# Expert tiles of a mixture-of-experts kernel taken two at a time on TensorE

## The diff under test

The tiles go by batches: (0), then (1, 2), (3, 4), ... (77, 78), 40 in all. In batch n PE turns the rows of both tiles of batch n + 1, turns h of both tiles of batch n - 1, does gate and up of both tiles of batch n, then down of both tiles of batch n - 1. `down` follows its `gate_up` by one batch instead of by three steps, and the pulled-ahead tail is gone. ACT and DVE get the same order by twos. On POOL a gather's due step is rounded up to an even one and waits for `gate_up` of tile i + 1; a store in an odd step i below 64 waits for `gate_up(i + 1)` as well. No arithmetic, buffer or DMA is added or removed.

```diff
+        BATCHES = [(0,)] + [(i, i + 1) for i in range(1, NTILE, 2)]
...
# POOL
-                due.setdefault(max(n * (NTILE - 16) // rest, -1 if had is None else had + 3), []).append(gathered + n)
+                at = max(n * (NTILE - 16) // rest, -1 if had is None else had + 3)
+                due.setdefault(at + at % 2, []).append(gathered + n)
             for i in range(NTILE + 3):
                 if i >= 3:
+                    if i % 2 and i < FULL:
+                        pool.wait_ge(gu_in_psum, i + 2)
                     scatter_out(i - 3)
                 for n in due.get(i, ()):
-                    pool.wait_ge(gu_in_psum, i + 1)
+                    pool.wait_ge(gu_in_psum, i + 2)
                     gather(n)
# ACT, for each batch: now = this one, before = the last one
+                for i in before:
+                    turn(i)
+                word = None
+                for i in now:
+                    if i == now[0]:
+                        word = place_down(i, 1, 3 if len(now) == 2 else 2)
                     gate(i)
+                    if i == now[0]:
+                        place_down(i, 3 if len(now) == 2 else 2, PER, word)
+                        word = place_down(now[1], 1, 2) if len(now) == 2 else None
+                    else:
+                        place_down(i, 2, PER, word)
+                for i in before:
+                    weigh(i)
# DVE
+            for n in range(1, NBATCH):
+                first, second = BATCHES[n]
+                next_ = BATCHES[n + 1] if n + 1 < NBATCH else None
...
+                if next_:
+                    evacuate(next_[0])
+                    tile = place_gate_up(next_[0], 1, PER - 1)
+                    evacuate(next_[1])
+                    place_gate_up(next_[0], PER - 1, PER, tile)
+                multiply(first)
+                if next_:
+                    tile = place_gate_up(next_[1], 1, PER - 1)
+                multiply(second)
+                if next_:
+                    place_gate_up(next_[1], PER - 1, PER, tile)
+                if first > 1:
+                    pick(first)
+                pick(second)
# PE
+            for n in range(NBATCH + 1):
+                now = BATCHES[n] if n < NBATCH else ()
+                before = BATCHES[n - 1] if n else ()
+                for i in BATCHES[n + 1] if n + 1 < NBATCH else ():
+                    turn_rows(i)
+                for i in before:
+                    turn_h(i)
+                for i in now:
                     gate_up(i)
-                    gate_up(i + 1)
-                if 2 <= i < NTILE + 2:
-                    turn_h(i - 2)
-                if i < NTILE - 2:
-                    gate_up(i)
-                if i >= 3:
-                    down(i - 3)
+                for i in before:
+                    down(i)
```

More of the change, by code:

```diff
@@ L583, in group_loaded @@
             return xs_loaded[xs_at(q * LG)[0] // LG], 16 * (n if q * LG < NXS + NXT else LG + n)
+        BATCHES = [(0,)] + [(i, i + 1) for i in range(1, NTILE, 2)]
+        NBATCH = len(BATCHES)
+        assert BATCHES[-1][-1] == NTILE - 1
         def ring_at(tile, h):
@@ L1122, in gate @@
                 nc.scalar.activation(hg[:, i % 2, :], p_gu[i % 2][:, 0:F], ACT.Silu).then_inc(silu_ready, 1)
-            for i in range(NTILE + 3):
-                if i == NTILE - 2:
-                    gate(i)
-                    gate(i + 1)
-                if 2 <= i < NTILE + 2:
-                    turn(i - 2)
-                if i < NTILE:
-                    tile = place_down(i, 1, 2)
-                    if i < NTILE - 2:
-                        gate(i)
-                    place_down(i, 2, PER, tile)
-                if i >= 3:
-                    weigh(i - 3)
+            for n in range(NBATCH + 1):
[7 more added lines that the diff above has]
+                        word = place_down(i, 1, 3 if len(now) == 2 else 2)
+                    gate(i)
+                    if i == now[0]:
[5 more added lines that the diff above has]
+                    weigh(i)
         @block.vector
@@ L1752, in early, with multiply @@
                 summed[c] = len(summed) + 1
[L1754 to L1765, removed]
+            def multiply(i):
                 dve.wait_ge(silu_ready, i + 1)
@@ L1770, in _, with pick @@
                     .then_inc(h_ready, 1)
-                if i + 2 < NTILE:
-                    place_gate_up(i + 2, PER - 1, PER, tile)
+            def pick(i):
+                if i // LG < NGRP - 1 or i % LG == 0:
+                    for part in range(2) if i // LG == NGRP - 1 else (i % LG,):
+                        pick_choice(i // LG, part)
+            evacuate(0)
+            pick(0)
+            evacuate(1)
+            evacuate(2)
+            pick(1)
+            place_gate_up(2, 1, PER)
+            multiply(0)
+            for n in range(1, NBATCH):
+                first, second = BATCHES[n]
+                next_ = BATCHES[n + 1] if n + 1 < NBATCH else None
+                if second == NXS:
+                    plane_ends()
+                if next_:
[12 more added lines that the diff above has]
+                pick(second)
             dve.wait_ge(early_loaded, 16 * 2 * NCH)
@@ L2105, in _ @@
             turn_rows(0)
[L2106 to L2110, removed]
-                    gate_up(i)
-                    gate_up(i + 1)
-                if 2 <= i < NTILE + 2:
-                    turn_h(i - 2)
-                if i < NTILE - 2:
-                    gate_up(i)
-                if i >= 3:
-                    down(i - 3)
+            for n in range(NBATCH + 1):
+                now = BATCHES[n] if n < NBATCH else ()
+                before = BATCHES[n - 1] if n else ()
+                for i in BATCHES[n + 1] if n + 1 < NBATCH else ():
[3 more added lines that the diff above has]
+                for i in now:
+                    gate_up(i)
+                for i in before:
+                    down(i)
             pe.wait_ge(early_loaded, 16 * 2 * NCH)
```

## The program it belongs to

```
weights, sel = top_k(softmax(x @ gate_w.T), 4)       # 2048 tokens, 60 experts
for each expert e:
    gu = x @ w13[e].T                                # 256 -> 2 x 176
    h = silu(gu[:, :176]) * gu[:, 176:]
    acc += cw[:, e] * (h @ w2[e].T)                  # 176 -> 256
```

## The kernel as it stood

| | us |
|---|---|
| median of 3 runs | 744.95 |
| lowest and highest of them | 742.39 and 745.54 |
| the profiled execution's own time | 742.18 |
| its span, first to last instruction | 740.4 |
| mean granted TensorE clock | 0.982 |

### Profiler output for the unedited kernel

One profiled execution on the slowest core, in us unless ns is written; L12 is line 12 of the kernel. 1 busy time (PEld: TensorE's weight loads), 2 busy tenths in 40 slices (PEclk: granted clock), 3 DMA queues, 4 the chain that ended last, 5 costly groups with the idle time before them and its releaser, 6 DMA issues.

```text
span 740.4 us, 18079 instructions
## 1 busy us (share of the span) xinstructions
PE 691.3 (93%) x5691; PEld 356.5 (48%) x5691; DVE 439.5 (59%) x1215; ACT 496.3 (67%) x847; POOL 324.3 (44%) x400
## 2 busy tenths in 40 slices
PE   8789999999999999997899999899988997898996
PEld 6623333434434343445687787344444443444442
DVE  6864543556634564527777535666655665666768
ACT  3677888788898888872222322676766776677883
POOL 4652434243322265337104644556454554545333
PEclk9989999999999999999879999999999999999999
DMA  5000000000022000039201322266665666667678
GB/s 186 2 1 1 1 1 1 1 1 30 30 73 74 30 30 1 30 93 201 29 29 4 91 61 65 82 209 211 194 197 173 199 213 203 202 206 207 197 263 277
DMA packets 43021, 75.90 MB, mean 103 GB/s; under 512 B 7944, under 2 KB 23756, under 8 KB 42932
## 3 DMA queue, kind: packets, MB, share of 16 engines
q1 hardware_dynamic: 33556, 53.81, 24.4%
q0 software_dynamic: 9376, 20.97, 9.6%
HBM read 58.07 MB, written 16.67 MB: 101 GB/s over the span
## 4 chain that ended last, share of the span: by engine, by line
PE 77%; DVE 11%; issue 4%; another core or an unknown queue 3%; SPq 2%; ACT 1%; DVEq 1%; DMA 1%; ACTq 0%
PE p_o L1898 17%; PE p_gu L2076 14%; PE p_s L1886 11%; PE p_y L2099 8%; PE p_xs L2060 3%; PE p_hT L2086 2%; PE bench L1817 2%; PE p_d L2000 2%; PE bench L1804 2%; PE p_d L2001 1%; PE p_d L2002 1%; PE bench L1912 1%; PE bench L1934 1%; PE bench L1950 1%
## 5 line engine op out<-in xcount | busy, mean ns | idle before, releaser
L1059 ACT ACTIVATE probs<-p_s 128x1024 f32<-128x1024 f32 x256 | 243.6, 1034 | 47.1 <-PE p_s L1886 45.5
L1681 DVE COPY placed<-ring 128x704 f32 x237 | 121.1, 538 | 48.2 <-SPq L681 29.8
L964 ACT ACTIVATE placed<-ring 88x512 f32 x237 | 140.2, 627 | 12.0 <-PE p_d L2002 9.1
L1898 PE MATMUL p_o<-probs,vext 128*32 128x512 f32 x1024 | 137.9, 612 | 0.5 <-issue 0.3
L944 POOL DMA_INDIRECT expert_out<-ys,goes_to x79 | 86.3, 1092 | 116.5 <-ACT ys L964 108.7
L2076 PE MATMUL p_gu<-placed,xsT 128*32 128x352 f32 x948 | 122.0, 469 | 4.0 <-issue 3.8
L2076 PE MATMUL p_gu<-ring,xsT 128*32 x316 | 112.1, 469 | 9.6 <-issue 4.9
L1886 PE MATMUL p_s<-qst,kst 64*128 64x512 f32 x512 | 95.6, 450 | 3.3 <-DVE kst L1491 1.6
L861 POOL DMA_INDIRECT members<-place,slot x48 | 47.3, 986 | 99.5 <-PE p_o L1898 83.6
L2099 PE MATMUL p_y<-placed,hT 88*32 88x256 f32 x948 | 87.6, 382 | 0.1
L915 POOL DMA_INDIRECT xs_low<-x_rows,choice_i x64 | 64.8, 1012 | 44.9 <-issue 20.0
(11 more groups left out here) (299 smaller groups left out, 1207.7 us busy)
## 6 DMA issues: line engine op xcount, KB each, us to landing
ring<-in_w_dram SPq DMA_DIRECT2D x60, 352.0 KB
ring<-in_w_dram SPq DMA_DIRECT2D x60, 176.0 KB
plane<-expert_out SPq DMA_DIRECT2D x10, 512.0 KB
x_rows<-rows SPq DMA_DIRECT2D x4, 520.0 KB, 3.4
x2T_kept<-xt SPq DMA_DIRECT2D x3, 512.0 KB, 2.9
x2r<-x2T_kept SPq DMA_DIRECT2D x3, 512.0 KB, 6.6
sup<-in_sup_dram SPq DMA_DIRECT2D x2, 704.0 KB, 6.3
expert_out<-ys,goes_to POOLq DMA_INDIRECT x79
```

Source lines behind the costliest of these rows:

```text
L964: return nc.scalar.activation(o, i_, ACT.Copy, **kw)
L1059: nc.scalar.activation(probs[:, j % NPB, :], p_s[j % NSB][:, :], ACT.Exp, scale=SCALE)\
L1681: last = v.tensor_copy(placed13[:, i % N13, h, :], ring[:, bass.ds(ring_at(tile, h), W13)])
L1898: last = mm(p_o[32 * g_:32 * g_ + 32, :], vext[c // 2][:, kb, rr // 2 + KP * h, :], probs[:, (2 * u + half) % NPB, h * QC:(h + 1) * QC], s ...
```

## Forecast, written ahead of the run

PE was taken to bound the routed experts, with stalls besides. PE's pace -10.9, weights +0.6, POOL -2, start and end +1.2 sum to -11.1 us: 734 us against median 744.95; own range 727 to 741, 8 in 10 710 to 748.

## On the chip

Change in run time: -1.1%.

The changed kernel takes 734.45 us (median of 4 runs, 731.03 to 737.07) beside 744.04 us for the kernel before; the ratio is 0.9893, with a 95% interval of 0.9851 to 0.9935 (it is estimated by itself and is not the quotient of the two medians, 0.987). The forecast was 734 us, and the time is right. The gain is a weaker hit: by the ratio it is 8.0 us (4.8 to 11.1), where the sum had 11.1.

A forecast was written before the change was run, and what follows sets the result against it.

The forecast's parts named there:

- PE's pace: PE in the routed experts: a batch of two pays the transpose/matmul switching once, 0.28 us saved per batch, -10.9 us.
- I cost both at nothing: PE's 5.26 us cover them: ACT and DVE in the new order: their work fits within PE's batch of 5.26 us, ACT needing 5.04; cost 0.
- ACT takes over: Rival at ACT: its waits add 0.28 us per batch and eat PE's gain; 745 us, no change; chance 0.11.
- Weights, +0.6: Weight hand-over from SP to DVE: six batches 1.5 us late, 9 us against 8.4 before; bounds -4 to +8 us.
- The third rival: Weight hand-over takes the bound: SP's notice 3 us later costs 11 us in 16 batches, 18 in six; 763 us; chance 0.17.
- PE late by over 3 us where a distance is 5: Sign of being wrong: PE over 3 us late where five tiles separate a tile from the one releasing its expert's notice.
- batches above 5.5 us with PE waiting for h: Sign of being wrong, on PE: batches longer than 5.5 us while PE waits for the product h or for silu.
- DVE's waits for SP of about 30 us: Sign of being right: DVE again waits about 30 us in all for SP's notices that weights have arrived.
- POOL, -2: POOL's gathers and stores: 12 stretches of spaced-out PE matmuls, 1.9 us each, 23 us against 25; bounds -25 to +11.
- A comb under each pair of gathers and none under single ones: Sign of being right: PE's matmuls come apart, 0.7 us between them, beside each two gathers on POOL, never beside one.
- Start and end, +1.2: Outside the steady batches: the start loses 1.2 us as `gate_up(1)` stands behind `turn_h(0)` and its product; the end 0.
- combs go: Rival at POOL: the new waits remove all 25 us of PE's spaced-out matmuls beside close DMA starts; 711 us; chance 0.2.

The follow-up runs named there:

- quiet kernel: Changed kernel with SP's weight-arrival notice moved ahead of its next load, without gathers of tiles 52 to 78 and stores of tiles 56 to 78: 700.0 us, 0.9367.
- control by twos: Changed kernel plus one register operation holding the count that ACT and DVE wait for at zero or more: 737.2 us, ratio 0.9897 to the kernel before.
- notice first: SP's notice of expert e-2 put ahead of its wait and load for expert e: changed kernel 721.0 us; kernel before with POOL's part 722.6 us.

## Review

### Why the prediction came out right

*PE's pace: right, in size too.* 5.26 us a batch; two more changes of kind cost 0.28 us again. The Trainium skill's page TensorEngine Tiling (Array Packing), Key Properties, has the drain at a change of mode; the rows put a pair of changes at 0.28 us, over twice the two drains of 53 ns estimated from its page TensorE: Matmul & The Clock Gate. What failed is the step behind it, that this gain shows whole in the time.

*"I cost both at nothing: PE's 5.26 us cover them": failed.* As work, ACT and DVE do fit: the quiet kernel runs at pace with ACT at 92%. What I put at nothing without a reason is that they start when they hear from PE, and that beside POOL's DMAs they hear late. In the changed kernel's late batches, with stores only:

```profile
700.03 0.96 POOL L949 DMA_INDIRECT expert_out<-ys,goes_to  x1 [2.63 <-ACT ys L974]
700.90 0.46 PE L2108 MATMUL p_gu<-ring,xsT 128*32 x1
701.29 0.96 POOL L949 DMA_INDIRECT expert_out<-ys,goes_to  x1 [0.30 <-issue]
702.88 0.32 ACT L1132 ACTIVATE hg<-p_gu 128x176 f32<-128x176 f32 x1 [0.96 <-PE p_gu L2108]
...
705.40 0.42 PE L2118 MATMUL p_hT<-ident,hh 128*88 128x128 f32 x2 [0.25 <-DVE hh L1771]
```

The first tile's last group of `gate_up` starts at 700.90 and takes 0.46 us; ACT is free at 701.9 and starts silu at 702.88, 1.5 us after that group's end. The trace enters the update of that semaphore at 702.86. Half a batch later PE waits for the second product. The four batches from 681.74 to 704.28 take 5.64 us each, more than two steps of 2.77. A product that has two steps of time absorbs this: PE's weight loads wait 1.0 us in all for h in the kernel tile by tile with POOL's part, and 16.9 us in the control by twos. Most of these 16.9 us lie in the six batches that wait for weights, not in late batches like this one. The rival "ACT takes over" (0.11) had 5.54 us a batch, near the 5.64 of the late part; its cause, too little margin of ACT's work, is ruled out by the kernel with POOL quiet.

*Weights, +0.6: the tiles right, the size not.* Forecast 9 us in six batches; measured 25.0 in just those six. The 1.5 us for a hand-over was right (10.8 us without combs). The other 14 us are combs that delay the notice of `down`, and the half clock behind each long wait (5.9 us). Against the 8.4 us before, the term is +16.6 and not +0.6, and it passes its upper bound of +8 twice over. The third rival, that the hand-over decides, had 18 us more for just these batches if the notice came 3 us later, and that part came; its other 11 us, in the 16 tiles at distance 6, did not (all batches outside the six together wait 6 us for h). So one of the prediction's own signs of being wrong came true: PE late by over 3 us where a distance is 5, in three batches. Another did too: batches above 5.5 us with PE waiting for h. And of the signs of being right, DVE's waits for SP of about 30 us did not come (18.6).

*POOL, -2: wrong by far, and on the side that saved the sum.* I carried over the combs' number and length, from a layout of four starts in 3.9 us. That layout did not come: in 7 of 12 pairs the stores start 1.8 us apart (523.15, 524.43, 526.19 and 527.97 are 4.8 us), in 5 the first store follows after 1.3 to 1.4. "A comb under each pair of gathers and none under single ones" came out roughly: the seven cost 0.6 to 0.9 us, the five up to 1.7, a single gather with a store 1.3 us behind up to 0.6; I had given 1.9 to every pair. All stall outside the weights' six, combs and small waits together, went from 31 to 19 us, which is -12 where the sum had -2. By itself, in the old order, the part is worth 17 us. The second error was to see nothing but PE's matmuls stand in a comb.

*Start and end, +1.2:* measured +1.3 (from 501.0 to 502.3 us outside the stretch).

In the terms of the sum, on the two profiles: pace -10.6, weights +16.6, combs and small waits -12.4, start and end +1.3, in all -5.1 and not -11.1. The number was right because the weights' term, 16 us too low, was largely made up by POOL's, 10 us too high. What is left is 5.1 us on the profiles and 8.0 by the ratio; that the time meets 734 to half a microsecond is luck. By parts of the change it is the same picture: POOL's part alone gives -17 where -2 was forecast, and the order by twos on top of it some +10 where it was -9 (pace, weights and start). This split depends on the order in which the parts are added: by twos first costs 26 us (1.0345), and POOL's part then gives 33. The rival "combs go" (711 us) had the right lever. It did not show because pairs of gathers still make combs, and because the order by twos loses to late notices what the shorter combs win.

What stays open: why indirect DMAs in a row stop PE's instructions and its notices. Shown is that gathers are needed for the combs, that loads of weights are not, and that three starts in a row cost 1 to 2 us, two gathers with a store 1.8 us behind 0.6 to 0.9, a store and a gather mostly 0 to 0.8. The shown end of POOL's instruction is no limit for it: in the row of three above the third ends at 594.68, and PE's groups still come apart at 595.46. The Trainium skill's page Perfetto Trace Analysis, DMA Instruction — SWDGE (GPSIMD), says that such an end marks the last descriptor written and not the data moved; no run here separates writing descriptors from moving rows. Whether stores alone in a row of three would make a comb was not tried either.

### What to carry to other kernels

Split a change into the parts that can stand alone before believing its total: here a short rule on when POOL may start a DMA is worth 17 us by itself, and the large reordering on top of it costs 10. An order that makes one engine's stream cheaper by taking look-ahead from the others should be priced with the notices as late as the trace shows them, not with the work alone; it pays once the delays are gone (here level with the notice first, 6.8 us ahead with POOL quiet). The fastest kernels that still compute everything have POOL's part and the notice first, in either order of the tiles: 2.3% (tile by tile) and 2.2% (by twos) below the changed kernel's control.

### What the runs showed of the hardware

- Three indirect DMAs started by POOL 1.3 us apart, a gather among them, come with PE's matmul groups 0.7 us apart instead of 0.2 to 0.3, and with semaphore updates of PE that are entered 1.9 to 2.8 us behind the matmul's end instead of 0.04. Without the gathers the combs are gone. Beside two stores 1.3 us apart, without a gather, an update was 1.5 us late. The mechanism is open.
- A change between transposes on the whole array and matmuls on 32 columns, and back, costs PE 0.28 us (5.26 against 5.54 us a batch; two steps of 2.77 before are 5.54 too).
- A wait of PE of 4 us was followed by 7 us at a granted clock of 0.51; without gathers, waits of 1.4 to 2.4 us left the clock at 1.00. With the notice first, a batch in which PE's work came apart for 3 us (552.6 to 555.6, 1.9 us of it lost) still lost it (`gate_up` 4.08 us).
